# Attention and feed-forward on eight cores: weights in pieces, kept as bfloat16, and constants on ScalarE's queue

**Profile.** The page is one execution under the profiler, slowest core; times in us unless marked ns, Lnnn a source line. Parts: engine busy times, 40 slices in busy tenths (PEclk is TensorE's granted clock), DMA queues, the critical chain, the costliest instruction groups (busy, mean ns, idle before and its releaser), DMA issues.

```text
span 5138.3 us, 90475 instructions; the slowest of 8 cores (5073.5 to 5138.3 us)
## 1 busy us (share of the span) xinstructions
PE 4700.2 (91%) x34944; PEld 2679.8 (52%) x34944; DVE 1264.8 (25%) x2424; ACT 2606.1 (51%) x2481; POOL 149.2 (3%) x206
## 2 busy tenths in 40 slices
PE   0899999899999999999699999889999889999797
PEld 0444444345555555555366665556665556665433
DVE  2555563003333333333120000210000210000300
ACT  1222220004444444444588887768887768887200
POOL 0000000000000000000000000000000000000011
PEclk9999999899999999999899999999999999999898
DMA  9545545934545554544736564646564645563795
GB/s 185 167 152 156 154 150 116 235 81 121 133 121 126 125 130 120 132 124 118 163 89 127 108 124 105 139 99 134 99 131 93 147 99 127 106 130 71 151 162 95
DMA packets 334682, 660.44 MB, mean 129 GB/s; under 512 B 64891, under 2 KB 247163, under 8 KB 303355
## 3 DMA queue, kind: packets, MB, share of 16 engines
q1 hardware_dynamic: 305181, 436.53, 28.7%
q0 software_dynamic: 29088, 218.12, 26.9%
HBM read 707.88 MB, written 131.22 MB: 163 GB/s over the span
## 4 chain that ended last, share of the span: by engine, by line
PE 81%; DMA 12%; DVE 2%; another core or an unknown queue 1%; issue 1%; ACT 1%; SPq 0%; POOL 0%; DVEq 0%; ACTq 0%; POOLq 0%
PE pO L347 17%; PE pF L310 17%; PE st L332 16%; PE pF L405 14%; PE st L270 9%; PE st L297 4%; DMA Wf<-wff 3%; PE st L283 2%; DMA out<-fo 2%; DMA xh<-x_full 2%; DMA x1c<-out 2%; DMA out<-xs 1%; PE pF L251 1%; DMA kb<-k_d 1%
## 5 line engine op out<-in xcount | busy, mean ns | idle before, releaser
L528 ACT ACTIVATE PT<-st,shift_b 128x1024 bf16<-128x1024 f32 x2048 | 2262.3, 1113 | 1040.6 <-PE st L332 1040.3
L347 PEld LDWEIGHTS pO<-vb,PT 128*128 128x128 bf16 x16384 | 1099.9, 98 | 515.7 <-issue 58.4
L347 PE MATMUL pO<-vb,PT 128*128 128x129 bf16 x16384 | 1271.3, 220 | 8.5 <-DVE xs L766 2.3
L332 PE MATMUL st<-qb,kb 128*128 128x512 bf16 x4096 | 1224.5, 381 | 53.7 <-DMA kb<-k_d 39.8
L405 PE MATMUL pF<-Wf,xn2T 128*128 128x512 bf16 x4096 | 1148.4, 383 | 95.9 <-DMA Wf<-wff 76.9
L310 PE MATMUL pF<-slot,Wq 128*128 128x512 bf16 x4096 | 1035.8, 379 | 0.0
L405 PEld LDWEIGHTS pF<-Wf,xn2T 128*128 128x128 bf16 x4096 | 394.7, 99 | 549.6 <-issue 123.2
L310 PEld LDWEIGHTS pF<-slot,Wq 128*128 128x128 bf16 x4096 | 380.0, 98 | 366.8
L775 DVE COPY fo<-pF 128x512 f32<-128x512 f32 x128 | 88.5, 691 | 1746.5 <-PE pF L412 1663.9
L332 PEld LDWEIGHTS st<-qb,kb 128*128 128x128 bf16 x4096 | 342.2, 98 | 225.6 <-issue 64.4
L270 PE MATMUL st<-ring,Wk 128*128 128x512 bf16 x2048 | 454.3, 380 | 0.0
(11 more groups left out here) (61 smaller groups left out, 1672.2 us busy)
## 6 DMA issues: line engine op xcount, KB each, us to landing
Wf<-wff POOLq DMA_DIRECT2D x32, 4096.0 KB, 30.7
xh<-x_full SPq DMA_DIRECT2D x60, 1024.0 KB, 7.9
vb<-v_d SPq DMA_DIRECT2D x32, 1040.0 KB, 8.8
xnT_d<-ring SPq DMA_DIRECT2D x16, 2048.0 KB, 8.8
Wq<-wq POOLq DMA_DIRECT2D x32, 1024.0 KB, 9.4
slot<-xnT_d SPq DMA_DIRECT2D x16, 2048.0 KB, 18.2
tab<-cs_q SPq DMA_DIRECT2D x128, 256.0 KB, 3.5
tab<-ss_q SPq DMA_DIRECT2D x128, 256.0 KB, 4.4
```

The lines of the kernel that those rows point to most:

```text
L332: mm = t.matmul(st[p % 2][:, c * 512:(c + 1) * 512], keys[:, (2 * p + c) * 128:(2 * p + c + 1) * 128], qb[u % 2][:], start=True, stop=True)
L347: mm = t.matmul(pOt[b][:, 0:129], PT[G % NPT][:, c * 512 + b * 128:c * 512 + b * 128 + 128], vb[kk % 2][:, 2 * p + c, 0:129], start=(p == ...
L528: s.activation(PT[G % NPT][:], st[p % 2][:], AF.Exp, scale=1.0 / math.sqrt(128.0), bias=shift_b[:, 0:1]).then_inc(s_exp, 1)
```

**Old kernel.**

| | before |
|---|---|
| three runs | 5114.59, 5371.38, 5802.27 us |
| the profiled execution | 5139.88 us |
| its span | 5138.3 us |
| TensorE matmul busy | 4700.2 us (91%) |
| ScalarE busy | 2606.1 us (51%) |
| VectorE busy | 1264.8 us (25%) |
| TensorE clock granted, mean of the core | 0.973 |
| Wf<-wff transfers | 32 of 4096 KB |

**Computes.**

```python
x = x + attn(_layernorm(x), wq, bq, wk, bk, wv, bv)     # x: (4, 4096, 4096) float32
x = x + ffn(_layernorm(x), gate, kernel, bias, lora_A, lora_B, lora_A_shared, lora_B_shared)
# attn: probs = softmax(q k^T / sqrt(128)); out = probs v, no output projection
# ffn:  base = x @ kernel + bias            # kernel: 4096 x 4096, 64 MB in float32
#       + B_eff (A_eff x) + B_shared (A_shared x), A_eff and B_eff chosen by gate
```

**Patch.** In pass 0 to 1, GpSimd reads each of the eight weight blocks in eight pieces, each released at a step of its own. After a block has landed, SyncE stores it to DRAM as bfloat16. Blocks 8 to 31 (passes 1 to 3 of the linear layer) are read in pieces from that copy by SyncE's queue, two pieces in each unit. The groups of the linear layer go in plain order of blocks. The constants, and the second half of the value bias with them, are loaded by ScalarE's queue, and so are the 32 value stores of stage A2 issued.

```diff
 def ffn_group(g):
-    return divmod(g, 4) if g < 24 else (6 + g % 2, (g - 24) // 2)
+    return divmod(g, 4)
 ...
+    wfb_d = nc.dram_tensor("wfb_d", [8, 128, 16384], BF16, kind="Internal")
 ...
     def pe_f(t, i):
 ...
         if m == 0:
-            if (g < 24 and c == 0) or g in (24, 25):
-                t.wait_ge(s_wf[w % 2], 16 * (w // 2 + 1))
+            if c == 0:
+                if w < 8:
+                    t.wait_ge(s_wf[w % 2], 128 * (w // 2 + 1))
+                else:
+                    t.wait_ge(s_wg[w % 2], 128 * ((w - 8) // 2 + 1))
 ...
     def act_stage_a(s):
-        s.wait_ge(s_cst, 16 * 6)
+        s.dma_start(idb[:], id_bf[:, :]).then_inc(s_cst, 16)
+        s.dma_start(bk_sb[:], bkT[:, :]).then_inc(s_cst, 16)
+        s.dma_start(bv1[:], bv[0:1, 0:512].to_broadcast([128, 512])).then_inc(s_cst, 16)
+        s.dma_start(bv2[:], bv[0:1, 512:1024].to_broadcast([128, 512])).then_inc(s_cst, 16)
+        s.dma_start(bq_sb[:], bqT[:, :]).then_inc(s_cst, 16)
+        s.dma_start(gate_b[:], gate[0:1, :].to_broadcast([128, NL])).then_inc(s_cst, 16)
+        s.dma_start(bf_sb[:], bff[:, :]).then_inc(s_cst, 16)
+        s.wait_ge(s_cst, 16 * 7)
 ...
+    def act_stage_a2(s):
+        for a in range(32, 64):
+            vstore(s, a)
 ...
     def dve_vevict(v, a):
 ...
-        if a == 32:
-            v.wait_ge(s_bv, 16)
 ...
     def sp_stage_a(y):
-        y.dma_start(idb[:], id_bf[:, :]).then_inc(s_cst, 16)
         for k in range(7):
             sp_xload(y, k)
-        y.dma_start(bq_sb[:], bqT[:, :]).then_inc(s_cst, 16)
-        ... (bk_sb, gate_b, bv1 and bf_sb in the same way)
 ...
-        y.wait_ge(s_os[1], 16 * 21)
-        y.wait_ge(s_os[2], 16 * 21)
-        y.dma_start(bv2[:], bv[0:1, 512:1024].to_broadcast([128, 512])).then_inc(s_bv, 16)
         sp_slot(y, 2)
         sp_slot(y, 3)
         for a in range(32):
-            if a >= 1:
-                sp_vstore(y, 32 + a - 1)
 ...
+    def wf_step(w, k):
+        return 5 * k - 14 if w == 0 else SG0 + 64 * (w - 1) + 1 + 7 * k
+
+    def sp_wkeep(y, w):
+        y.wait_ge(s_wf[w % 2], 128 * (w // 2 + 1))
+        y.dma_start(wfb_d[w], Wf[w % 2][:].rearrange("p e q -> p (e q)")).then_inc(s_wb, 16)
+
+    def sp_wf(y, w, k):
+        if k == 0:
+            y.wait_ge(s_f, 4 * (w - 1))
+            y.wait_ge(s_wb, 16 * min(8, w - 1))
+        y.dma_start(Wf[w % 2][:, 4 * k:4 * k + 4, :].rearrange("p e q -> p (e q)"),
+                    wfb_d[w % 8][:, 2048 * k:2048 * k + 2048]).then_inc(s_wg[w % 2], 16)
 ...
     def sp_stage_b(y):
 ...
             if u + 1 < NU:
                 sp_xs(y, u + 1)
+            if tt >= 1:
+                w, k = divmod(u - H + 1, 4)
+                if 1 <= w <= 8 and k == 0:
+                    sp_wkeep(y, w - 1)
+                if w >= 8:
+                    sp_wf(y, w, 2 * k)
+                    sp_wf(y, w, 2 * k + 1)
 ...
         sp_x1store(y, NU - 1)
-        for c in range(4):
-            sp_x1load(y, 12 + c)
+        sp_x1load(y, 12)
+        for k in range(2, 8):
+            sp_wf(y, 24, k)
+        sp_x1load(y, 13)
+        for k in range(8):
+            sp_wf(y, 25, k)
+        sp_x1load(y, 14)
+        sp_x1load(y, 15)
+        for w in range(26, 32):
+            for k in range(8):
+                sp_wf(y, w, k)
 ...
-    def pool_wf(g, w):
+    def pool_wf(g, w, k):
 ...
+        g.wait_ge(s_qk, 16 * H + step)
+        g.dma_start(Wf[w % 2][:, 4 * k:4 * k + 4, :].rearrange("p e q -> p (e q)"),
+                    wff[w][:, 2048 * k:2048 * k + 2048]).then_inc(s_wf[w % 2], 16)
 ...
     def pool_program(g):
 ...
-        pool_wf(g, 0)
-        pool_wf(g, 1)
-        for f in range(NFG * NT):
+        for sg in range(-16, 1536):
+            for w in range(8):
+                for k in range(8):
+                    if wf_step(w, k) == sg:
+                        pool_wf(g, w, k)
+            for f in range(ffn_done(sg - 2), ffn_done(sg - 1)):
+                pool_out(g, f)
+        for f in range(ffn_done(1534), NFG * NT):
             pool_out(g, f)
-            tt, n = divmod(f, NFG)
-            if n % 4 == 3 and n < 24:
-                pool_wf(g, 8 * tt + n // 4 + 2)
-            if n >= 30 and tt < 3:
-                pool_wf(g, 8 * (tt + 1) + n - 30)
```

More of the change, by code:

```diff
@@ L54, in ffn_group @@
 def ffn_group(g):
-    return divmod(g, 4) if g < 24 else (6 + g % 2, (g - 24) // 2)
+    return divmod(g, 4)
 def ffn_last(tt, c):
-    return NFG * tt + 26 + 2 * c
+    return NFG * tt + 29 + c
 def build_program():
@@ L131, in build_program @@
     Wv2 = at("Wv2", [128, EC, 512], BF16, RB + 16 * K1 + 128)
-    bv2 = at("bv2", [128, 512], F32, RB + 70 * K1)
+    bv2 = at("bv2", [128, 512], F32, RB + 72 * K1 + 512 + 3 * 1056)
     kb0 = at("kb0", [128, S], BF16, RB)
@@ L190, in build_program @@
     s_tk = sem("tk")
-    s_bv = sem("bv")
     s_v, s_ve = sem("v"), sem("ve")
@@ L220, in build_program @@
     s_wf = [sem(f"wf{i}") for i in range(2)]
+    s_wb = sem("wb")
+    s_wg = [sem(f"wg{i}") for i in range(2)]
     s_f, s_fe = sem("f"), sem("fe")
@@ L254, in pe_stage_a @@
     def pe_stage_a(t):
-        t.wait_ge(s_cst, 16 * 6)
+        t.wait_ge(s_cst, 16 * 7)
         for j in range(4):
@@ L685, in dve_stage_a @@
         on.then_inc(s_one, 1)
-        v.wait_ge(s_cst, 16 * 6)
+        v.wait_ge(s_cst, 16 * 7)
         for j in range(5):
@@ L876, in sp_tabk, with vstore @@
         y.dma_start(tabK[:, 1, :], ss_k[:, n * 512:(n + 1) * 512]).then_inc(s_tk, 16)
-    def sp_vstore(y, a):
+    def vstore(q, a):
         if a < 32:
@@ L886, in sp_vstore @@
         pos = 4 * n + order(n)[1][tc]
-        y.wait_ge(s_ve, a + 1)
-        y.dma_start(v_d[h0:h0 + 4, :, pos, :].rearrange("h p d -> p h d"),
+        q.wait_ge(s_ve, a + 1)
+        q.dma_start(v_d[h0:h0 + 4, :, pos, :].rearrange("h p d -> p h d"),
                     osv[a % 3][:]).then_inc(s_ov[a % 3], 16)
@@ L980, in sp_stage_a @@
                     sp_xload(y, k)
-            sp_vstore(y, 4 * n)
-            sp_vstore(y, 4 * n + 1)
+            vstore(y, 4 * n)
+            vstore(y, 4 * n + 1)
             for k in (nx + 6, nx + 7):
@@ L985, in sp_stage_a @@
                     sp_xload(y, k)
-            sp_vstore(y, 4 * n + 2)
+            vstore(y, 4 * n + 2)
             if n == NG - 1:
@@ L991, in sp_stage_a @@
                 sp_spill(y, 2 * n + 3)
-            sp_vstore(y, 4 * n + 3)
+            vstore(y, 4 * n + 3)
             nx += 8
-        y.wait_ge(s_os[1], 16 * 21)
-        y.wait_ge(s_os[2], 16 * 21)
-        y.dma_start(bv2[:], bv[0:1, 512:1024].to_broadcast([128, 512])).then_inc(s_bv, 16)
         sp_slot(y, 2)
@@ L1005, in sp_stage_a @@
                 y.wait_ge(s_os[0], 16 * 22)
+                y.wait_ge(s_os[1], 16 * 21)
+                y.wait_ge(s_os[2], 16 * 21)
                 for i in range(3):
@@ L1011, in sp_stage_a @@
                 sp_tab(y, 0)
-        sp_vstore(y, 63)
         y.wait_ge(s_ve, 64)
@@ L1158, in pool_wq @@
         g.dma_start(Wq[h % 2][:].rearrange("p e q -> p (e q)"), wq[h]).then_inc(s_wq[h % 2], 16)
-    def pool_wf(g, w):
-        tt, fb = divmod(w, 8)
-        if w < 2:
+    def pool_wf(g, w, k):
+        step = wf_step(w, k)
+        if k == 0 and w < 2:
             g.wait_ge(s_q, 4 * H)
[L1164 to L1168, removed]
+        elif k == 0:
+            g.wait_ge(s_f, 4 * (w - 1))
+            g.wait_ge(s_wb, 16 * (w - 1))
+        g.wait_ge(s_qk, 16 * H + step)
+        g.dma_start(Wf[w % 2][:, 4 * k:4 * k + 4, :].rearrange("p e q -> p (e q)"),
+                    wff[w][:, 2048 * k:2048 * k + 2048]).then_inc(s_wf[w % 2], 16)
     def pool_out(g, f):
@@ L1219, in _ @@
             act_stage_a(s)
+            act_stage_a2(s)
             act_stage_b(s)
```

**Forecast.** TensorE was taken to bound the kernel, busy 4700.2 of 5138.3 us; 65 + 33 + 45 + 20 + 40 = 203 us, less some 5 for stores and small waits, gave 4940 us, range 4865 to 5035.

**After the run.** New time over old: 0.9601, so faster.

The changed kernel is faster: its time is 0.9601 of the kernel before (95% interval 0.9562 to 0.9639). The profiled execution took 4931.18 us, where that of before took 5139.88. In some executions of both kernels the cores of one die were granted a lower clock than the others; the ratios leave these out, so the medians over all executions (5242.99 and 4930.52 us) are not what is compared.

What follows compares the result with a forecast made beforehand.

Steps and rivals of the forecast that it cites:

- The waits for the blocks: Linear layer, pass ends: blocks asked for 64 steps earlier, with half the bytes, take off most of TensorE's 76.9 us; 65 us back.
- The first keys and the second normalization: First unit of pass 1 and pass boundaries: paced pieces stop bursts delaying keys, attention store and reload; 33 and 45 us back.
- The bfloat16 copy: Linear layer's blocks: pieces at half the bytes, two landing in about 5.8 us, inside the unit before use; within the 65 us.
- Stage A2: TensorE's waits for slots (13.5 us) and evictions (13.2 us), behind the late bias and SyncE's ordered queue: about 20 us goes.
- the start: Kernel start: VectorE sits 67.94 us until the last constant lands; transfers near saturation, so 40 us counted and not more.
- The other side: SyncE's ordered queue: last two pieces of 24 blocks 12 us late, some 290 us of waits, 5230 us; slower by over 2% 0.03.
- The terms of stage B: From first query to the end: 65 us for block waits, 33 for first keys, 45 for the second normalization's reload.

**Why the prediction was right, and where two of its terms were not.**

The predicted 4940 us and the measured 4930 agree, and faster by 4% was forecast and came. The main cause of the outcome is the time at which the linear layer's weight blocks are asked for, and how long one holds the transfer engines. From the first query to the end, the changed kernel took 208 us less than before on the slowest core: the plain order of blocks brought 100 us of that, float32 blocks in pieces, each asked for at a step of its own, 77 more, and the bfloat16 copy 31 more, all of it in the tail (86, 78 and 37 by the medians over eight cores). The parts of the predicted sum were sized less well than the sum.

**The waits for the blocks (65 us forecast).** Right in the mechanism: the prediction let blocks be asked for earlier and took TensorE's waits for them off. The old order used the last two blocks of a pass in alternation, so that a block's buffer fell free only a group or two before its use. With the plain order put alone into the kernel before, the waits for the blocks, 76.9 us, were gone, and the whole kernel took 0.9854 of the time. Only 29.7 us of these waits had lain in the attention, and 47.1 in the tail. Attention took 76 us less (3545.6 against 3621.9 us from first query to last score matmul): beside the 29.7 us, the waits for the second normalization fell by 32 us, and TensorE's busy time by 14.5 over the span. The tail took 24 us less, as other waits rose there.

**The first keys and the second normalization (33 + 45 us forecast).** The prediction blamed the same bursts for TensorE's waits for the first keys of pass 1 and for the second normalization at the ends of the passes, where the last attention store and the reload of what the normalization needs stood behind a block. The mechanism was right, the size too small by some 36 us: the first went from 39.8 us to 1.1, the second from 77.6 to 2.8. I had left 33 us of the second with the tail's own transposes, and the tail had none of it: all four waits lay at the two pass boundaries. A float32 block of 4 MB landed in 30.5 us, and the store of 256 KB that fell in behind one took 28.94 us, not 3.0. With float32 pieces instead of whole blocks, at the same order, attention took another 77 us less (3468.7 us). What was asked for first mattered as well: with whole blocks of the bfloat16 copy asked for by GpSimd 3 us ahead of that store, it took 16.8 us and the reload 21.2, and the waits for the second normalization were 25.4 us; with the same blocks asked for by SyncE after the reload, 3.6, 11.2 and 4.9 us.

TensorE also ran faster: it was busy for 4677.9 us, not 4700.2, with the same matmuls, and the mean granted clock rose from 0.973 to 0.990. The prediction had no term for that. The timeline of before shows it behind one wait of 23.70 us (start, length, engine and line):

```profile
3372.04 1.01 PE L365 MATMUL pF<-idb,xn 128*128 128x128 bf16 x8 [23.70 <-DVE xn2T L803]
3372.85 1.06 PE L332 MATMUL st<-qb,kb 128*128 128x512 bf16 x2
...
3378.02 0.59 PE L332 MATMUL st<-qb,kb 128*128 128x512 bf16 x2
```

The same two matmuls take 1.06 us right after the wait, at the lower of the clock's two levels (1.2 GHz; granted 0.50 from 3372.04 to 3377.1 us), and 0.59 us five us later, at the higher (2.4 GHz; granted 1.00 from 3378 to 3384). The waits for the first keys show it too: in 2470 to 2590 us the granted clock was 0.83 before, and 0.94 in that stage (2470 to 2561 us) after. Such a wait costs more than its own length.

**The bfloat16 copy.** The prediction put half the bytes beside the order as a reason for the pass ends. With blocks in paced pieces it is not one: without the copy, all blocks read as float32, attention took 3468.7 us, with the copy 3470.1. The copy gains only in the tail, where nothing is left to hide a transfer behind: 312.2 us there, and 299.9 with the copy read whole, against 344.8 with float32 pieces. In whole times the step is from 0.9697 of the time before to 0.9601, and 25 us between the profiled executions. In the tail it is the bytes and not the other queue: read whole through GpSimd's queue, between the output stores, the copy's tail took 294.9 us, and whole float32 blocks through that same queue took 345.0 in the kernel with the plain order alone. Half the bytes and the missing cast were not parted. The Trainium skill, "DMA: Bandwidth & Descriptors", section "SWDGE vs HWDGE vs iDMA", says that a cast during a transfer can only be issued from GpSimd; the float32 blocks all went that way, and the copy's tail on GpSimd's queue shows that leaving that way was not what helped there.

**Stage A2 (20 us) and the start (40 us).** Wrong, both. The prediction took TensorE's waits for slots and evictions in stage A2 to go with the late bias and SyncE's ordered queue, and VectorE's wait for the last constant to be 40 us of the start. The step that failed is the one that took an engine's wait for the price of what ended it. With the constants and value stores alone moved to ScalarE's queue the kernel took 1.002 of the time before. At the start VectorE did begin 31 us earlier (38.13 us, not 69.26), but TensorE's two large waits there came to 148.3 us after and 153.6 before, and the first key matmul came 9 us earlier at the median (134.1, not 143.2), since the fifth group of tokens still landed late:

```profile
124.78 4.93 DVE L606 BATCH_NORM_STATS2 stat<-xh 128x6 f32<-128x512 f32 x8 [37.12 <-DMA xh<-x_full]
```

That is the timeline after: VectorE waited 37.12 us for tokens, and the transfer engines were 92% busy until 133.8 us. Asking for the 4 MB of value weights later moved the first key matmul to 107.5 us, so it was the transfers that set it; and the queries still began no earlier (1143.0 against 1138.3 us). What in stage A takes the earlier start back stays open. I had written that the transfers are near saturation and counted 40 us all the same.

In stage A2 the value stores left SyncE's ordered queue, and landed later. The issues of 880 to 960 us, before and after:

```profile
v_d<-osv SPq DMA_DIRECT2D x7, 130.0 KB, 26.6
```

```profile
slot<-xnT_d SPq DMA_DIRECT2D x10, 2048.0 KB, 32.6
v_d<-osv ACTq DMA_DIRECT2D x4, 130.0 KB, 36.8
```

The stores are small, and stand among ten reads of 2 MB, as many as in the same stretch before; SyncE now asks for them without stores in between, and its queue took 95% of the engines there (91.9% before). VectorE's wait for the bias, 30.0 us, is gone, but its waits for these stores rose from 34.7 to 57.5 us over the stage. The Trainium skill, same page, section "Issuing engines are not separate DMA queues", says that transfers started by different engines run on the same 16 and interleave. The trace agrees: on a queue of their own the stores landed no sooner, in 36.8 us where it had been 26.6.

**The other side.** The prediction's way to a slower kernel, last pieces 12 us late for each of 24 blocks, did not come: TensorE never waited for a weight block after the change, and a piece of 512 KB landed in 5.6 us at the median.

**The sum.** The terms of stage B were 65 us short (143 forecast, 208 measured from the first query to the end), those ahead of it 60 us too large (60 forecast; at the first query 0.4 measured on the slowest cores and 4 at the median). That the total came within 10 us is luck: these two errors cancel. The changes in part, each against the kernel before: the order 0.9854; float32 pieces, with the constants and value stores moved, 0.9697; the copy as well 0.9601.

**What to carry to other kernels.**

A large transfer costs more than its own wait: here what was asked for a few us behind a block of 4 MB came late by about as long as the block took. So read what else stood in the queues at that time, and ask for the block earlier, in pieces, or behind what the end of the pass needs. An order of work that frees a buffer one block earlier cost nothing else here and took 1.5% off the time; half the bytes paid where nothing was left to hide the transfer behind. An early start of one engine is worth what the next thing to land allows: follow the chain from it to the next transfer before counting it, and then to the end of its stage: here a first key matmul 27 us earlier left nothing there.

**What the runs showed of the hardware.**

A 4 MB destination filled from float32, with a cast, landed in 30.5 us at the median in the passes, and from bfloat16, uncast, in 13.9 us through SyncE's queue and 16.1 us through GpSimd's: about half for half the bytes read. A store of 256 KB took 28.94 us when such a cast had been issued 3 us ahead of it, 16.8 us when an uncast block of 4 MB had been, and 3.6 us when the block was asked for after the store and the reload. The granted clock of TensorE was 0.50 in the 5 us behind a wait of 23.70 us, and 1.00 right after them.
